# A graph layer and a mixture of experts on one core: the order of work where one group of nodes hands over to the next

### Which function is being tuned?

```python
def gnn(x, edge_row, edge_col, W1, b1, W2, b2):          # 100,000 edges, 6250 nodes
    agg = jax.ops.segment_sum(x[edge_col], edge_row, num_segments=6250)
    return ((agg + x) @ W1 + b1) @ W2 + b2

def ffn(x, Wr, br, W1, b1, ..., W2, b2, ..., Wo, bo):    # 8 experts, width 256
    w = softmax(mean(x, axis=0) @ Wr + br)               # x has a leading axis of 1
    h = relu(bn(einsum('bfd,edh->bfeh', x, W1) + b1))
    h = relu(bn(einsum('bfeh,ehk->bfek', h, W2) + b2))
    y = einsum('bfeh,ehd->bfed', h, Wo) + bo
    return einsum('bfed,fe->bfd', y, w)

x = x + gnn(layernorm(x), src, dst, ...)                 # x: 6250 x 256, float32
x = x + ffn(layernorm(x)[None], ...)[0]
```

### Which lines change?

In the last step of a group (e = 7, not in the last group) all three engines take another order. On TensorE, L3 of step x - 1 and the first half of L2 come first, then the next group's logits (taken out of the end of step 6), then the first half of L1 of step x + 1, and its second half just ahead of the second half of L2. ScalarE takes z2(x, 0) ahead of both z1. VectorE takes weigh(x - 1, 0), lo2(x, 0), maxima and lo1(x + 1, 0) in this order, then pairs of gathered rows, then lo1(x + 1, 1). No operation is added, taken out or resized.

```diff
--- before.py
+++ after.py
@@ -723,8 +723,11 @@
                 g, e = divmod(x, EX)
                 after = g + 1 < G
                 two = after and nhalf(g + 1) == 2
+                turn = after and e == EX - 1
                 if after and e == 6:
                     y_high(g + 1, 0)
+                if turn:
+                    z2(x, 0)
                 if x + 1 < EX * G:
                     z1(x + 1, 0)
                 if after and e == 5:
@@ -733,13 +736,14 @@
                     z1(x + 1, 1)
                 if e == 1:
                     weights_T(g)
-                z2(x, 0)
+                if not turn:
+                    z2(x, 0)
                 if two and e == 6:
                     y_high(g + 1, 1)
                 if after and e == 5:
                     normalise(g + 1)
                 z2(x, 1)
-                if after and e == 7:
+                if turn:
                     exps(g + 1)
 
 
@@ -1199,19 +1203,18 @@
                 g, e = divmod(x, EX)
                 after = g + 1 < G
                 two = after and nhalf(g + 1) == 2
+                turn = after and e == EX - 1
                 for p in plan[x][0]:
                     add_pair(p)
-                if x + 1 < EX * G:
+                if x + 1 < EX * G and not turn:
                     lo1(x + 1, 0)
                 if after and e == 6:
                     y_low(g + 1, 0)
-                if after and e == 7:
-                    maxima(g + 1)
                 if e == 2:
                     biases(g, 0)
                 for p in plan[x][1]:
                     add_pair(p)
-                if x + 1 < EX * G:
+                if x + 1 < EX * G and not turn:
                     lo1(x + 1, 1)
                 if after and e == 5:
                     shift(g + 1)
@@ -1219,9 +1222,16 @@
                     x_and_bias(g + 1, 0)
                 if x:
                     weigh(x - 1, 0)
+                if turn:
+                    lo2(x, 0)
+                    maxima(g + 1)
+                    lo1(x + 1, 0)
                 for p in plan[x][2]:
                     add_pair(p)
-                lo2(x, 0)
+                if turn:
+                    lo1(x + 1, 1)
+                else:
+                    lo2(x, 0)
                 if two and e == DUE - 1:
                     rows_add(g + 1, 0)
                     statistics(g + 1, 0)
@@ -1587,12 +1598,17 @@
                 if x:
                     L3(x - 1, 0)
                 L2(x, 0)
+                if turn:
+                    logits(g + 1)
+                    L1(x + 1, 0)
                 for p in plan[x][2]:
                     entries(p)
                 if two and e == 6:
                     y_T(g + 1, 1)
                 if e == 2 and nhalf(g) == 2:
                     biases(g, 1)
+                if turn:
+                    L1(x + 1, 1)
                 L2(x, 1)
                 for p in plan[x][3]:
                     entries(p)
@@ -1604,8 +1620,6 @@
                     biases(g, 0)
                 if after and e == 5:
                     y_T(g + 1, 0)
-                if after and e == 6:
-                    logits(g + 1)
             for half in range(2):
                 L3(EX * G - 1, half)
```

### Where does the old version spend its time?

How to read it: one execution, slowest core, us unless ns; L and a number is a source line. 1 busy time by engine, 2 the same in 40 slices (tenths; PEclk the granted TensorE clock), 3 DMA queues, 4 the chain that set the end, 5 groups by cost and what they waited for, 6 DMA issues and landing times.

```text
span 1385.7 us, 25967 instructions
## 1 busy us (share of the span) xinstructions
PE 1221.1 (88%) x8205; PEld 826.2 (60%) x8205; DVE 1190.6 (86%) x3474; ACT 879.9 (63%) x1625; POOL 808.5 (58%) x864
## 2 busy tenths in 40 slices
PE   2967888766889888999999999999999999999998
PEld 2855565354666555566656566565666667676665
DVE  9999898877879777898898989889898899898854
ACT  7888543465566545666566655656657676767775
POOL 2100000777777777777777777777777777777100
PEclk9978899999999999999999999999999999999999
DMA  9500111834343343433434344343433434343100
GB/s 286 172 1 31 54 53 54 260 106 120 105 126 104 114 122 107 132 106 115 126 107 135 104 121 119 108 134 106 128 114 108 132 105 130 104 128 112 41 12 12
DMA packets 82235, 150.86 MB, mean 109 GB/s; under 512 B 16855, under 2 KB 55034, under 8 KB 82100
## 3 DMA queue, kind: packets, MB, share of 16 engines
q0 software_dynamic: 39840, 108.84, 27.6%
q1 hardware_dynamic: 42260, 40.36, 9.1%
HBM read 129.87 MB, written 19.27 MB: 108 GB/s over the span
## 4 chain that ended last, share of the span: by engine, by line
PE 35%; POOL 20%; issue 9%; DMA 6%; DVE 6%; ACT 1%; DVEq 1%; ACTq 0%
POOL gbuf L519 20%; PE PB L1537 9%; PE PA L1521 9%; DMA gbuf<-xn_hilo,dsti 6%; PE PL L1555 3%; PE PN L1555 3%; PE PT L1555 3%; DVE acc L1040 2%; PE PT L1470 1%; PE PT L1471 1%; PE PL L1470 1%; PE PN L1470 1%; DVE xt L1159 1%; PE PL L1471 1%; DVE onehot L971 1%
## 5 line engine op out<-in xcount | busy, mean ns | idle before, releaser
L519 POOL DMA_INDIRECT gbuf<-xn_hilo,dsti x830 | 794.0, 957 | 453.6 <-issue 230.4
L1521 PE MATMUL PA<-yT,wsplit 128*128 128x512 f16 (+3 forms) x1440 | 297.0, 345 | 1.9 <-DVE h L1136 1.9
L1537 PE MATMUL PB<-h,wsplit 128*128 128x512 f16 (+3 forms) x1440 | 293.0, 341 | 0.0
L712 ACT ACTIVATE h<-PB,bnt,bns 128x512 f16<-128x512 f32 (+3 forms) x240 | 167.7, 699 | 185.6 <-PE PB L1537 182.6
L701 ACT ACTIVATE h<-PA,bnt,bns 128x512 f16<-128x512 f32 (+3 forms) x240 | 167.3, 697 | 179.2 <-PE PA L1521 178.9
L1521 PEld LDWEIGHTS PA<-yT,wsplit 128*128 128x128 f16 x1440 | 137.5, 99 | 91.7 <-issue 5.6
L1537 PEld LDWEIGHTS PB<-h,wsplit 128*128 128x128 f16 x1440 | 137.9, 99 | 86.8 <-issue 1.5
L1142 DVE TENSOR_TENSOR h<-PB,h 128x512 f16<-128x512 f32 (+3 forms) x240 | 140.4, 587 | 47.9 <-ACT PB L713 46.8
L971 DVE TENSOR_SCALAR onehot<-iota_row,srel 128x128 f16<-128x128 f16 x830 | 181.3, 276 | 0.0
L713 ACT ACTIVATE PB<-PB,bnt,bns 128x512 f32<-128x512 f32 (+3 forms) x240 | 159.6, 665 | 0.0
L702 ACT ACTIVATE PA<-PA,bnt,bns 128x512 f32<-128x512 f32 (+3 forms) x240 | 159.5, 665 | 0.0
(11 more groups left out here) (244 smaller groups left out, 1846.9 us busy)
## 6 DMA issues: line engine op xcount, KB each, us to landing
gbuf<-xn_hilo,dsti POOLq DMA_INDIRECT x830, 2.8
xt<-x_whole_bins SPq DMA_DIRECT2D x49, 128.0 KB
out<-xt SPq DMA_DIRECT2D x49, 128.0 KB
acc<-in_x SPq DMA_DIRECT2D x4, 1536.0 KB
x_whole_bins<-acc SPq DMA_DIRECT2D x4, 1536.0 KB, 12.0
xn_hilo<-xt SPq DMA_DIRECT2D x24, 256.0 KB, 2.1
h<-in_L_ffn_W SPq DMA_DIRECT2D x16, 256.0 KB, 5.0
h<-in_L_ffn_Wo SPq DMA_DIRECT2D x8, 256.0 KB, 5.1
```

Source lines behind the costliest of these rows:

```text
L519: pool.indirect_dma_start(gbuf[:, k % SLOTS, :], None, xn_dram, bass.IndirectOffsetOnAxis(dsti[:, k:k + 1], 0)).then_inc(gat[k % SLOTS], 16)
L712: nc.scalar.activation(h2[:, e % 2, 0, h, 0:w], PB[:, h, 0:w], ACT.Relu, bias=sh, scale=sc)
L1521: last = T_.matmul(PA[:, h, 0:w], wsp[0][:, e, k, wp, h * P:(h + 1) * P], yT[:, g % 2, yp, k, 0:w], start=n == 0, stop=n == 5)
L1537: last = T_.matmul(PB[:, h, 0:w], wsp[1][:, e, k, wp, h * P:(h + 1) * P], h1[:, e % 2, yp, k, 0:w], start=n == 0, stop=n == 5)
```

### What were the times without the change?

| | |
|---|---|
| time, median of 3 runs | 1385.58 us (1384.54 to 1385.6) |
| the profiled execution's own time | 1387.51 us |
| its span in the profile | 1385.7 us |
| granted TensorE clock, mean | 0.973 of full speed |
| PE (TensorE matmul) busy | 1221.1 us, 88% |
| DVE (VectorE) busy | 1190.6 us, 86% |
| ACT (ScalarE) busy | 879.9 us, 63% |
| POOL (GpSimd) busy | 808.5 us, 58% |
| gathers (L519) | 830, from 239.9 us to 1286.8 us |

### Did it help?

New time over old: 1.0061, so slower.

The changed kernel takes 1394.39 us (median of 8 runs, 1392.49 to 1395.94) against 1385.63 us before (8 runs, 1384.54 to 1387.17): a ratio of 1.0061, with a 95% interval of 1.0050 to 1.0072. No operation was added. The forecast range was 1381.5 to 1390.5 us.

The account below looks back on a forecast made before the run. Gathers bound the kernel between 400 and 700 us, TensorE and gathers both from 1000 to 1290 us. About 1 us gained in late turns, 0.9 us lost in the last, nothing elsewhere: 1385.4 us, range 1381.5 to 1390.5 us.

Parts of the forecast that it names:

- At most 3.4 us can be removed: TensorE's wait ahead of the logits after 1000 us: 2.9 us in three turns plus 0.46 us in the last could go.
- In the last turn TensorE will stand for 1.36 us where it stood for 0.46: Last turn, ahead of the third layer: TensorE waits for VectorE's second low half of step 6, a loss of 0.9 us.
- In the other late turns the pairs of gathered rows hide most of the wait: Late turns before the last: one or two pairs, 0.43 us each, hide most of the added 0.6 us; gain about 1 us.
- The gather-paced part gives nothing, only turns after about 1000 us can move the end: Between 400 and 700 us GpSimd's gathers set the pace, so TensorE savings become waiting; only five later turns count.
- At worst 1395 us, if VectorE stands still with sums queued behind it: VectorE stands still about 1.9 us a turn; if all reached TensorE in five turns, 9.5 us more; slower had chance 0.20.

### Why was the prediction wrong?

**The main cause.** In a group's last step the change took both halves of the next group's first layer from ahead of the third layer. That was TensorE's only work there that waits neither for a gather nor for a shared PSUM bank nor for VectorE's last low half. Without it pairs of gathered rows and the third layer stand one behind the other, and TensorE waits ahead of the third layer: in the trace 1.29, 0.92, 1.10, 0.97 and 1.49 us in the five turns after 1000 us, where it had waited 0.35, 0, 1.21, 0.56 and 0.46 us, ahead of the logits. With half of the first layer put back, the five turns after 1000 us took 90.7 us in the trace; they take 94.5 us with the change and 90.5 us before it. With the order changed in these five turns alone the kernel was 0.32% (4.4 us) slower, in the nine earlier ones alone 0.25% (3.5 us); together that is 0.57%, beside 0.61% for the whole change.

**"At most 3.4 us can be removed": right as a bound, but there was nothing to remove.** The forecast took the idle time of the weight loads, 2.9 us, where the products themselves had waited 2.1 us; with the last turn's 0.46 that is 2.6 us. And the wait ahead of the logits was one for the low half of y, which the first layer needs as well. With only the logits moved, 0.35, 1.22, 0.56 and 0.47 us, as before, stood ahead of the first layer, and the time was unchanged (ratio 1.0000).

**"In the last turn TensorE will stand for 1.36 us where it stood for 0.46": right, a little short.** It stood for 1.49 us, until VectorE's low half of step 6's second half was there. There are no pairs of gathered rows in this turn.

**"In the other late turns the pairs of gathered rows hide most of the wait": the step that failed first.** It priced only the wait for the low half, and not the loss of the first layer's two halves, about 1.3 us each, that had covered it. In these four turns two pairs lie between the step before's second third-layer result and the next third layer, so both use the same of the three shared PSUM banks, and TensorE waited on until VectorE had also taken the weighted sum out of it: at the turn out of group 9 the low half was there at 1056.52 us, the sum at 1057.30, and the layer started at 1057.45 after 1.29 us of idle time. The other three waits were 0.92, 1.10 and 0.97 us. The five turns grew by 4.0 us, 2.9 of them in these four, where the forecast had a gain of 1 us in the four and a balance of zero. A pair is no cover either: with one more of them ahead of the third layer, it waited 1.25 us itself for the bank, and the kernel stayed slow (ratio 1.0069). Nor is the bank the whole cause: with the pairs behind the third layer, TensorE merely arrived earlier and stood for the low half, and only 0.7 of the 4.0 us came back.

**"The gather-paced part gives nothing, only turns after about 1000 us can move the end": wrong, by 3.5 us with the order changed before 1000 us alone.** The forecast took it that idle time on TensorE costs nothing there, as the gathers keep their pace; they do (239 between 400 and 700 us in both kernels), and a part of the loss is made up: the seven turns out of groups 2 to 8 grew from 168.3 to 178.8 us, which is more than the whole program did. What the forecast left out is the clock and the bunching. Three pairs in a row outrun the gathers. At the turn out of group 5 of the changed kernel TensorE waited 1.04, 0.97 and 0.80 us, its granted clock fell to 0.58 over the next four microseconds, and the third layer took 2.77 instead of 1.47 us. With the pairs put behind the third layer, in early and late turns, the seven took 169.6 us, the mean clock went from 0.967 back to 0.975, that of the kernel before, and about half of the loss or more went (ratio 1.0024; 0.7 us of it in the late turns). Whether the clock or the waits themselves cost the 3.5 us stays open: the turn out of group 7 grew by 1.6 us with no fall of the clock. How late an execution is by step 5 of group 9 differs, and does not follow its early turns: 0.4 us for the whole change, 4.0 us with the order changed in the early turns alone, 4.2 us with only the logits moved, which costs nothing over many runs.

**"At worst 1395 us, if VectorE stands still with sums queued behind it": the right time by the wrong way, a coincidence.** VectorE does stand still until ScalarE has half of the second layer, for 1.32 us at the turn out of group 9, and not 1.9. But the sums were not there to be done: TensorE forms that pair only after the first layer's first half, at 1061.95 us, when VectorE had already begun its subtraction at 1061.70 us. So no sum of gathered rows stood ready behind this wait.

### What carries over to other kernels?

Before taking an operation forward, list what it waits for, its input, its output buffer's last reader and that reader's place in its own queue, and then what the operation that it overtakes was covering: independent work ahead of a wait hides the wait for as long as the work lasts, and taking it away brings the wait out. If a dependent operation is moved to save a wait, check that the operation that now comes first does not need the same thing. In a stretch that another engine paces, do not take idle time for free: here part of it reached the end, and the granted clock fell behind three waits of about 1 us in a row.

### What did the runs show of the hardware?

At the turn out of group 5 the granted clock fell after three waits of 0.8 to 1.04 us, none of them long by itself, and the work behind ran at 1.2 GHz, 2.77 us for what takes 1.47. Averaged over a kernel's runs, the granted clock was 0.965 to 0.967 for the three kernels with three pairs bunched ahead of the third layer in the early turns, and 0.974 or 0.975 for all others; single executions overlap (0.970 occurs on both sides). Indirect gathers of 128 rows each followed one another every 1.25 us in the gather-paced stretch, before and after the change (239 in 300 us).
